# Padding a 64-column chunk to 128 and narrowing the causal masks of the maximum tiles to 32 columns

## The diff under test

Layer 0's last hidden chunk uses all 128 columns (rows in the down pass), the zeros included. In the strip form of a diagonal maximum tile, except the first tile of a head, each strip takes as its keys a window that ends with its own last query: in the second piece the window is shifted back, in the first it is made of two halves, the first half of the piece and the half that ends there. The number of columns stays, and the mask covers the last 32 columns and not 128.

```diff
--- before.py
+++ after.py
@@ -341,7 +341,6 @@
     NCH = 4 if sparse else 3
     BLOCKS = B * T // BANK
     BT = BANK // P
-    MEMB = [P] * 8 if sparse else [P] * 5 + [HID[0] - 5 * P]
     SEQ = CHUNKS[layer]
     passes = [(0, 0), (0, 1)] + ([(1, 0)] if sparse else [])
     TURN_AFTER, DOWN_AFTER = ("h", 1, 1), [("h", half, NCH - 1 if sparse else NCH - 2) for half in range(2)]
@@ -472,9 +471,8 @@
             inverse_deviation(pool, 0)
 
     def low_part(ops, engine, k, half, m):
-        w = MEMB[half * NCH + m]
         engine.wait_ge(high_done, hidden_no(k, half, m) + 1)
-        ops.tensor_tensor(hT[1][0:w, half, m], hid[0:w, half, m], hT[0][0:w, half, m].bitcast(F32),
+        ops.tensor_tensor(hT[1][:, half, m], hid[:, half, m], hT[0][:, half, m].bitcast(F32),
                           ALU.subtract).then_inc(low_done, 1)
 
     def low_qk(ops, engine, k, c):
@@ -526,11 +524,10 @@
     def scalar(act, heads_before, late, beside):
         def chunk_gate(k, half, m):
             n = hidden_no(k, half, m)
-            w = MEMB[half * NCH + m]
             act.wait_ge(gate_full, n + 1)
             after(act, hid_done, n - 1)
             func = ACT.Silu if sparse else ACT.Sigmoid
-            nc.scalar.activation(act_gate[0:w, n % 2], banks(k, ("h", half, m))[0:w, 0], func).then_inc(gate_taken, 1)
+            nc.scalar.activation(act_gate[:, n % 2], banks(k, ("h", half, m))[:, 0], func).then_inc(gate_taken, 1)
 
         def magnitude(k, half, m):
             act.wait_ge(hid_done, hidden_no(k, half, m) + 1)
@@ -539,11 +536,10 @@
             nc.scalar.activation(mag[:, m], hid[:, half, m], ACT.Abs).then_inc(mag_done, 1)
 
         def high_part(k, half, m):
-            w = MEMB[half * NCH + m]
             act.wait_ge(kept if sparse else hid_done, hidden_no(k, half, m) + 1)
             if m == 0:
                 after(act, down_done, k * 2 + half - 1)
-            nc.scalar.activation(hT[0][0:w, half, m], hid[0:w, half, m], ACT.Copy).then_inc(high_done, 1)
+            nc.scalar.activation(hT[0][:, half, m], hid[:, half, m], ACT.Copy).then_inc(high_done, 1)
 
         def high_qk(k, c):
             for w in range(2):
@@ -649,12 +645,11 @@
     def vector(dve, late, beside):
         def hidden(k, half, m):
             n = hidden_no(k, half, m)
-            w = MEMB[half * NCH + m]
             dve.wait_ge(gate_taken, n + 1)
             dve.wait_ge(up_full, n + 1)
             after(dve, low_done, hidden_no(k - 1, half, m) + 1)
-            nc.vector.tensor_tensor(hid[0:w, half, m], banks(k, ("h", half, m))[0:w, 1],
-                                    act_gate[0:w, n % 2], ALU.mult).then_inc(hid_done, 1)
+            nc.vector.tensor_tensor(hid[:, half, m], banks(k, ("h", half, m))[:, 1],
+                                    act_gate[:, n % 2], ALU.mult).then_inc(hid_done, 1)
 
         def rest_qk(k, c):
             for w in range(2):
@@ -798,13 +793,12 @@
                 pe.wait_ge(hid_done, hidden_no(at, kind[1], kind[2]) + 1)
 
         def up(k, half, m):
-            w = MEMB[half * NCH + m]
             for which, full in ((0, gate_full), (1, up_full)):
                 wait_taken(k, ("h", half, m), which)
-                out = banks(k, ("h", half, m))[0:w, which]
+                out = banks(k, ("h", half, m))[:, which]
                 for ki in range(KI):
                     for c, (wp, xp) in enumerate(passes):
-                        ins = nc.tensor.matmul(out, w_up_parts[wp][:, which, ki, half * NCH + m, 0:w],
+                        ins = nc.tensor.matmul(out, w_up_parts[wp][:, which, ki, half * NCH + m],
                                                xT[xp][k % 2][:, ki], start=(ki == 0 and c == 0),
                                                stop=(ki == KI - 1 and c == len(passes) - 1))
                 ins.then_inc(full, 1)
@@ -839,11 +833,10 @@
                     pe.wait_ge(heads_before.s_done, B * 4)
             for i in range(BT):
                 for m in range(NCH):
-                    w = MEMB[half * NCH + m]
                     for c, (wp, hp) in enumerate(passes):
                         ins = nc.tensor.matmul(
-                            ps_down[:, i // 2, (i % 2) * D:(i % 2 + 1) * D], hT[hp][0:w, half, m, i * P:(i + 1) * P],
-                            w_down_parts[wp][0:w, half * NCH + m],
+                            ps_down[:, i // 2, (i % 2) * D:(i % 2 + 1) * D], hT[hp][:, half, m, i * P:(i + 1) * P],
+                            w_down_parts[wp][:, half * NCH + m],
                             start=(half == 0 and m == 0 and c == 0 and i % 2 == 0),
                             stop=(half == 1 and m == NCH - 1 and c == len(passes) - 1),
                             skip_group_check=True)
@@ -1480,16 +1473,29 @@
             pe.wait_ge(stack_loaded[g], (b + 1) * STACK_LOADS)
         banks_free(pe, ("M", no))
         strip = P if no < AHEAD else VW
+        corners = diagonal and strip == VW and i > 0
         for e in range(2):
             head, out = 2 * p + e, head_at(("M", no), e, w)
             for c in range(0, P, strip):
-                ins = nc.tensor.matmul(out[c:c + strip], q_stack[g][0:PRODUCTS, head, i * P + c:i * P + c + strip],
-                                       k_stack[g][0:PRODUCTS, head, piece * BANK:piece * BANK + w], start=True, stop=True)
+                keys = keys_up_to(g, head, i * P + c + strip, piece, w) if corners else \
+                    k_stack[g][0:PRODUCTS, head, piece * BANK:piece * BANK + w]
+                ins = nc.tensor.matmul(out[c:c + strip], q_stack[g][0:PRODUCTS, head, i * P + c:i * P + c + strip], keys,
+                                       start=True, stop=True)
             if diagonal:
+                last = VW if corners else P
                 for c in range(0, P, strip):
-                    ins = nc.tensor.matmul(out[c:c + strip, w - P:w], ident_b[:, c:c + strip], causal[:], start=False,
+                    ins = nc.tensor.matmul(out[c:c + strip, w - last:w], ident_b[:, c:c + strip],
+                                           causal[:, c:c + VW] if corners else causal[:], start=False,
                                            stop=True, skip_group_check=True)
         ins.then_inc(max_full, 1)
+
+    def keys_up_to(g, head, end, piece, w):
+
+
+        if piece:
+            return k_stack[g][0:PRODUCTS, head, end - w:end]
+        half = k_stack[g][0:PRODUCTS, head, 0:w // 2]
+        return bass.AP(half.tensor, half.offset, [half.ap[0], [end - w // 2, 2], [1, w // 2]])
 
     def early_tensor(pe, k, n):
         if layer == 1 and (k, n) == FIRST_TURN[1]:
```

## What the kernel has to compute

```python
x = L0_attn_x
xn = _layernorm(x, axis=-1)
s = _L0_attn_ref(xn, L0_attn_wq, L0_attn_wk, L0_attn_wv, L0_attn_wo)
g = _silu(_L0_ffn_ref(xn, L0_ffn_w1, L0_ffn_w2, L0_ffn_w3))
x = x + s * g
xn = _layernorm(x, axis=-1)
s = _L1_attn_ref(xn, L1_attn_W_attn, L1_attn_b_attn, L1_attn_W_proj, L1_attn_b_proj)
g = _silu(_L1_ffn_ref(xn, L1_ffn_w_gate, L1_ffn_w_up, L1_ffn_w_down))
x = x + s * g
...
# both attentions: 16 heads of 16, softmax over the keys up to the query
scores = jnp.einsum('bhqd,bhkd->bhqk', q, k) * scale
scores = jnp.where(causal, scores, jnp.finfo(scores.dtype).min)
attn = jax.nn.softmax(scores, axis=-1)
...
# layer 0's feed-forward: 704 hidden columns, ternary weights
x1 = _bitlinear(x, w1)
x2 = _bitlinear(x, w2)
hidden = jax.nn.sigmoid(x1) * x2
return _bitlinear(hidden, w3)
```

## Baseline

| What | Value |
|---|---|
| Time, median of 3 runs | 1622.4 us |
| Profiled execution: time, span | 1614.49 us, 1612.7 us |
| TensorE (PE) busy | 1491.4 us (92%), 22426 matmuls |
| Weight loads (PEld) busy | 966.3 us (60%) |
| VectorE (DVE) busy | 1257.1 us (78%) |
| ScalarE (ACT) busy | 940.6 us (58%) |
| GpSimd (POOL) busy | 482.4 us (30%) |
| Chain that ended last: PE, DVE | 79%, 12% of the span |

### Its profile

How to read it: one execution, slowest core, us unless ns; L and a number is a source line. 1 busy time by engine, 2 the same in 40 slices (tenths; PEclk the granted TensorE clock), 3 DMA queues, 4 the chain that set the end, 5 groups by cost and what they waited for, 6 DMA issues and landing times.

```text
span 1612.7 us, 52082 instructions
## 1 busy us (share of the span) xinstructions
PE 1491.4 (92%) x22426; PEld 966.3 (60%) x22426; DVE 1257.1 (78%) x1923; ACT 940.6 (58%) x1354; POOL 482.4 (30%) x647
## 2 busy tenths in 40 slices
PE   3999998999999999887999999985899999999996
PEld 3877775555555555446888888874455555555543
DVE  6665646898988988827888888886699898898861
ACT  4654453776776766673444444430477677676674
POOL 2454541235334344341000000000133433433434
PEclk9999998999999999999999999997799999999999
DMA  3468712433514425013122112235542451442401
GB/s 114 128 166 185 191 67 68 109 72 103 127 48 130 102 64 173 3 56 123 34 80 79 61 66 80 76 72 106 82 124 58 105 127 44 127 105 60 105 4 53
DMA packets 119973, 148.21 MB, mean 92 GB/s; under 512 B 10720, under 2 KB 92768, under 8 KB 119392
## 3 DMA queue, kind: packets, MB, share of 16 engines
q1 hardware_dynamic: 119744, 144.88, 34.6%
HBM read 93.19 MB, written 50.86 MB: 89 GB/s over the span
## 4 chain that ended last, share of the span: by engine, by line
PE 79%; DVE 12%; issue 3%; DMA 2%; ACT 2%; POOL 1%; SPq 0%; POOLq 0%; DVEq 0%; ACTq 0%
PE ps L1486 15%; PE ps L1528 14%; PE ps L1550 14%; PE ps L807 13%; PE ps L844 10%; DVE max_in L1378 5%; PE ps L818 4%; PE ps L1490 3%; PE ps L1464 3%; PE ps L829 2%; ACT a_probs L1350 1%; PE ps L1454 1%; PE ps L776 1%; DVE f_hT L477 1%; DVE f_beats L692 1%
## 5 line engine op out<-in xcount | busy, mean ns | idle before, releaser
L1378 DVE TENSOR_REDUCE max_in<-ps 128x2 f32<-128x1024 f32 (+3 forms) x768 | 702.6, 948 | 136.7 <-PE ps L1486 81.8
L1350 ACT ACTIVATE a_probs<-ps 128x1024 f32<-128x1024 f32 (+3 forms) x768 | 599.9, 809 | 268.7 <-PE ps L1528 265.8
L1486 PE MATMUL ps<-a_stack 96*32 96x512 bf16 (+5 forms) x5736 | 423.5, 331 | 30.4 <-DVE max_in L1378 18.8
L1528 PE MATMUL ps<-a_stack 99*32 99x512 bf16 (+3 forms) x6144 | 389.1, 330 | 10.0 <-DMA a_stack<-maxT 3.8
L1550 PE MATMUL ps<-a_probs,a_v 128*17 128x512 f32 (+3 forms) x3072 | 321.9, 492 | 2.7 <-ACT a_probs L1350 0.9
L1486 PEld LDWEIGHTS ps<-a_stack 96*32 96x32 bf16 (+1 forms) x5736 | 162.3, 97 | 236.7 <-issue 94.8
L807 PE MATMUL ps<-f_xT,f_up 128*128 128x512 f32 (+1 forms) x1152 | 289.8, 403 | 12.2 <-DVE f_xT L637 4.4
L1283 POOL TENSOR_SCALAR_AFFINE_SELECT a_probs<-a_probs 128x512 f32<-128x512 f32 x256 | 166.4, 650 | 379.1 <-ACT a_probs L1350 379.1
L807 PEld LDWEIGHTS ps<-f_xT,f_up 128*128 128x128 f32 (+1 forms) x1152 | 213.9, 189 | 67.6 <-DVE f_hid L656 6.7
L1490 PE MATMUL ps<-causal,ident_b 128*32 128x128 bf16 (+1 forms) x3820 | 216.0, 221 | 0.0
L1528 PEld LDWEIGHTS ps<-a_stack 99*32 99x32 bf16 x6144 | 134.6, 97 | 121.5 <-DVE max_in L1378 33.9
(11 more groups left out here) (99 smaller groups left out, 1315.3 us busy)
## 6 DMA issues: line engine op xcount, KB each, us to landing
a_stack<-qk_parts SPq DMA_DIRECT2D x384, 128.0 KB
qk_parts<-f_parts SPq DMA_DIRECT2D x32, 768.0 KB, 5.9
values<-f_v_out SPq DMA_DIRECT2D x16, 544.0 KB, 4.3
a_v<-values SPq DMA_DIRECT2D x64, 136.0 KB, 2.8
gate<-f_g_out SPq DMA_DIRECT2D x16, 512.0 KB, 3.0
a_g_in<-gate SPq DMA_DIRECT2D x32, 256.0 KB, 3.8
f_x_in<-in_x SPq DMA_DIRECT2D x8, 512.0 KB, 4.9
a_x_old<-in_x SPq DMA_DIRECT2D x16, 256.0 KB, 2.9
```

What stands on the lines that cost most here:

```text
L1350: nc.scalar.activation(probs[:, at:at + 2, 0:w], pair_at(("E", no), w), ACT.Exp).then_inc(exp_done, 1)
L1378: nc.vector.tensor_reduce(max_in[:, gn % 2, piece, 2 * p:2 * p + 2, i], pair_at(("M", no), w), AX.X, ALU.max).then_inc(max_taken, 1)
L1486: ins = nc.tensor.matmul(out[c:c + strip], q_stack[g][0:PRODUCTS, head, i * P + c:i * P + c + strip], k_stack[g][0:PRODUCTS, head, piece * ...
L1528: ins = nc.tensor.matmul(out[c:c + VW], k_stack[g][0:PRODUCTS + MAXROWS, head, j * P + c:j * P + c + VW], q_stack[g][0:PRODUCTS + MAXROWS, ...
```

## A guess before measuring

TensorE was taken to bound the attention stages, VectorE having about a seventh to spare. Masks free 20 to 24 us, VectorE gives back a quarter, leaving about 17; the chunk adds 1: 1604 us, range 1592 to 1617.

## Timing with the edit

Change in run time: -1.5%.

The changed kernel takes 1597.06 us (median of 4 runs, 1591.69 to 1601.95) against 1621.64 us for the kernel before in the same comparison: 24.6 us less, ratio 0.9852 with a 95% interval of 0.9822 to 0.9881. The profiled execution took 1596.45 us, its span 1594.7 us.

What follows compares the result with a forecast made beforehand.

Steps and rivals of the forecast that it cites:

- the chunk of 64: Layer 0's down pass holding the odd chunk: at most some 0.3 us of switching per block, eight blocks, counted 1 us.
- The masks on TensorE: Attention stages: quarter-width masks save 0.045 us in each of 816 sets, 37 us; half to two thirds remains, 20 to 24 us.
- VectorE's share: Attention stages: VectorE's small reserve gives back a quarter or so of the freed mask time, leaving about 17 us.
- The feared way to slower: Attention score sets: strips reading different keys lose side-by-side rate, 816 sets grow 0.05 us each, near 1640 us; slower 0.05.
- a short mask set might have kept its 0.06 us: Attention mask sets: weight loading holds a short set at 0.06 us, so almost nothing changes; chance within 0.2%: 0.09.

## Afterwards

### Why the time was right and two of its terms were not

**The main cause.** The kernel is 24.6 us faster for two reasons of nearly equal size, which add up. With the narrow masks alone it took 1607.86 us, 13.2 us less than before; with the padded chunk alone 1609.41 us, 11.6 us less. The masks shorten a set of four strips from 0.06 to 0.03 us of TensorE in the attention stages; the padding shortens the down pass that holds the odd chunk, the 64-column one, from 4.38 to 2.96 us in each of eight blocks.

**The time.** Forecast was 1604 us, 18 us below the time before, in a range from 1592 to 1617; measured 1597.06 us. The sum came near partly by luck: it counted 1 us for the padding, which brought 11.6, and 17 us for the masks, which brought 13.2, and the two errors partly cancelled.

**The step that failed: the chunk of 64.** The prediction read its price from "the down pass that holds it" at 162.45 us, 24 matmuls at 0.12 us, and counted 1 us. That pass doesn't hold it. Each block has two down passes of 24 matmuls; the one with 64-row matmuls starts at 147.23 us, right after the transposes, and took 4.38 us where the other took 165.32 - 162.45 = 2.87 us. The timeline merges neighbours and prints one form for all of them, `128*128`, so the forms have to be asked for by line. The right row would have given 1.5 us times 8, or 12 us; measured with the padding alone, 11.6 us. The term was about 10 us too small.

**Why 64 rows were dear.** The odd chunk's two matmuls stood between those of 128 rows, four times a pass, which makes eight changes of height. With the eight 64-row matmuls moved to the end of the pass there are two changes, and the pass took 3.22 us with the same instructions. Part of the delay of the last change falls on the matmul behind the pass, so the pass is taken together with the 16 matmuls that follow it: 153.62 - 147.23 = 6.39 us in the mixed order, 158.11 - 152.88 = 5.23 us grouped, 154.00 - 149.12 = 4.88 us without any change of height. That is 1.51 / 8 = 0.19 us and 0.35 / 2 = 0.18 us a change. The Trainium skill, page "TensorEngine Tiling (Array Packing)", section "Key Properties", says that a change of tiling mode drains TensorE. If going from 128 to 64 rows is such a change, which that section doesn't say, these passes agree with it, at 0.18 to 0.19 us each. The matmuls' median duration doesn't show it (282 ns before, 283 ns after); the distance between starts does, and so does the mean duration of the 64-row matmuls, 330 ns mixed and 291 ns grouped.

**The masks on TensorE: right in kind.** The prediction expected that a set of a quarter of the columns keeps more than a quarter of its time, so that half to two thirds of 37 us, 20 to 24 us, are freed. From the starts, 816 sets times 0.03 us make 24 us. TensorE's busy time in the attention stages fell by only 894.20 - 876.02 = 18.2 us, but it holds waits as well: with the maxima halved and every matmul in place it was 864.59 us, 29.6 us lower, in the kernel before. The reason that the prediction gave, weight loads that a short mask can't hide, wasn't tested. The Trainium skill, page "TensorEngine Tiling (Array Packing)", section "Instruction Overhead", gives each matmul an overhead of about 60 cycles, below which fewer columns bring nothing; at 2.4 GHz that would be an estimated 25 ns. The 0.028 us of a set of four side by side lie near it, but no run here tells such a floor from the weight loads.

**The second step that was off: VectorE's share.** The prediction let TensorE set the pace and took VectorE's reserve of a seventh of each stage to give back a quarter of the freed time, which left 17 us; the masks alone brought 13.2 us (7.9 to 15.9 by the interval), so of the 24 us between a third and two thirds did not arrive. VectorE was holding the kernel up already before the change: with every row maximum taken over half its columns and all matmuls in place, the kernel before fell by about 46 us. With the narrow masks taken out altogether, which frees about as much again on TensorE, the time fell by only another 4.9 us (the two intervals overlap) and the attention stages of its trace by 9.8 us, and the row maximum grew from 6.5% to 24.0% of the chain in layer 0's attention stage. TensorE's weight loads waited for the maxima for 115.4 us in the kernel before, 129.9 us with the narrow masks alone and 161.8 us without them; the first rise, 14.5 us, is of the size of the 11 us that are missing there. How much of the missing mask time VectorE holds and how much is lost between TensorE's own instructions still stays open, since such waits can overlap running matmuls: with halved maxima on both sides the whole change was worth 29.7 us, half way between the 25 us of a loss on TensorE's side and the 35 us of a loss to VectorE.

**The feared way to slower.** Strips that read different keys might have lost their side-by-side rate, and a short mask set might have kept its 0.06 us. Neither happened: 384 columns still take 0.16 us, and the mask set takes 0.03 us.

**Why the two profiles show only 18 us.** In layer 0's gate pass the profiled runs differ by just 235.2 - 230.5 = 4.7 us (first feed-forward matmul to first score strip), although the down passes gained 11. The first maximum tile, which is computed early, in the gate pass, waits there for the load of its keys. It waited 5.55 us in the profiled run of the changed kernel and 0.4 us in that of the kernel before. The padding isn't needed for it: with the masks alone, whose gate pass is that of before, it was 3.60 us. Why it varies is open. The profiled run before was also quicker (1614.49 us) than the timed ones.

### What to carry to other kernels

A matmul with fewer rows than its neighbours can cost more than one padded with zeros: 1.42 us a pass for eight 64-row matmuls of 24 here. Compare the distances between starts of two passes that should be alike, and ask for the forms before pricing a row, since the timeline names only the first.
When a busy engine is relieved, halve its partner's work in a trial too. VectorE, 82% busy beside a TensorE at 96% in the attention stages, was holding up some 46 us.

### What the runs showed of the hardware that was not expected

A change of matmul height between 128 and 64 rows costs 0.18 to 0.19 us, and the median duration of the matmuls (282 and 283 ns) doesn't show it. A chunk of 64 columns in the up pass costs nothing of the kind: 8 matmuls of 64 columns and 8 of 128 took 157.30 - 153.62 = 3.68 us before, and 16 of 128 columns 157.66 - 154.00 = 3.66 us after.

After the wait for the first load of keys, in layer 0's gate pass, TensorE ran at the lower clock for some microseconds. Stretches of the changed kernel (start and end, us, busy us and instructions of PE, PEld, DVE, ACT and POOL, then the TensorE clock granted, the DMA share and GB/s):

```profile
96.50:102.00 5.50, 0.03 (x1) 0.00 (x0) 1.52 (x4) 0.44 (x1) 1.27 (x1) 0.91 1.06 185
102.00:106.80 4.80, 4.72 (x16) 3.29 (x17) 1.18 (x2) 1.24 (x2) 0.00 (x0) 0.50 1.08 386
106.80:112.00 5.20, 5.20 (x34) 4.74 (x32) 3.40 (x10) 2.19 (x5) 2.21 (x2) 0.90 0.14 49
```

TensorE was idle for 5.5 us, and the granted clock was then 0.50, that is 1.2 GHz, while it was busy again for 4.72 of 4.80 us. The work from the maximum tile that had waited to the next down pass took 109.26 - 102.08 = 7.18 us, against 105.27 - 100.76 = 4.51 us in the run before, where the clock stayed at 1.00. So the idle 5.55 us came with another 2.7 us at the lower clock, 8.2 us in all, and this wait, which was 0.4 to 5.6 us in the profiled runs, may be part of why single runs of one of these kernels differ by up to 18 us (1593.22 to 1611.44 us with the 64-row matmuls grouped); that link was not tested.
